# A four-layer graph network on one core: the last layer's diagonal turned by the identity, six more partial sums, and 30 unread products

### Which function is being tuned?

```python
deg = maximum((adj != 0).sum(-1), 1)          # adj: 4096 x 4096 of 0 and 1, symmetric, ones on the diagonal
h = maximum(layernorm(x), 0); x = x + L0(h)   # x: 4096 x 256; the same line for L1, L2, L3
# L0: A = adj + I; A scaled by rsqrt of its row sums on both sides;
#     leaky_relu(A @ concat(h[:2048] @ weightr, h[2048:] @ weightd) + bias)
# L1: adj scaled by its degrees on both sides; (A @ h) @ W1.T + b1
# L2: adj + I, scaled; tanh((A @ h) @ W2.T + b2)
# L3: a_norm = rsqrt(deg) * (adj + I) * rsqrt(deg); relu((a_norm @ h + h) @ W3 + b3)
```

### Which lines change?

Three things change. First, the diagonal of layer 3: VectorE now scales the normalized rows themselves by the degrees (`make_diag_part`, once per pair in the course of layer 2), GpSimd stores them, the queue loads them in layer 3, and TensorE adds them behind four of the seven products with four 128-column f32 products by the identity; GpSimd no longer patches layer 3's slabs. Second, the partial sums: six short ones in the first rows (two of them with two steps, two with four, two with six), each of which a later one of the same half continues from that step and adds into DRAM by an accumulating DMA; the ten later ones begin and end elsewhere, and the sum of all steps in the stream goes from 169 to 179. Third, the start: 30 products of 256 columns whose result nobody reads stand behind the first `input_product`, and the roots of the stream are taken by GpSimd instead of by Newton steps on VectorE, with the order of VectorE's work for a pair rearranged and fewer operations in `g`. Besides, two `conv` of layer 1's first step move behind the last fetch of layer 0, and the first swaps places with the second.

```diff
-LENGTHS = (8, 10, 12, 14, 14, 14, 20, 21, 28, 28)
+IDLE_TURNS = 30
+EARLY = ((7, 0, 0, 2), (7, 1, 0, 2), (6, 1, 0, 4), (5, 1, 0, 4), (4, 1, 0, 6), (3, 1, 0, 6))
+UNITS = EARLY + ((3, 0, 0, 8), (4, 0, 0, 10), (5, 0, 0, 12), (6, 0, 0, 14), (7, 0, 2, 16), (7, 1, 2, 16),
+                 (6, 1, 4, 22), (5, 1, 4, 24), (4, 1, 6, 27), (3, 1, 6, 30))
-CONV_TURN = {2: 1, 7: 2, 1: 3, 5: 4, 6: 5}
+CONV_TURN = {7: 1, 2: 2, 1: 3, 5: 4, 6: 5}
...
+            if u < len(EARLY) and at == UNITS[u][3]:
+                break
...
-                    copied_behind[min(j + 3, T - 1)].append(u)
+                    copied_behind[min(j + (2 if u < len(EARLY) else 3), T - 1)].append(u)
...
+            def load_diag_part(i):
+                sp.wait_ge(product_done, 7 * 2 * NC)
+                sp.wait_ge(diag_part_stored[i], 16)
+                sp.dma_start(diag_parts[:, i], diag_dram[i]).then_inc(diag_part_in[i], 16)
...
+            def rsqrt_var(i):
+                pool.wait_ge(pair_var_made, i + 1)
+                pool.tensor_tensor(root[:, 2:4], radicand[:, 2:4], power[:, 2:4], ALU.pow).then_inc(pair_root_made, 1)
+            def rsqrt_deg(i):
+                pool.wait_ge(deg_pair_made, i + 1)
+                pool.tensor_tensor(root[:, 0:2], radicand[:, 0:2], power[:, 0:2], ALU.pow).then_inc(deg_root_made, 1)
...
+                    if first > 0:
+                        before = [v for v in range(u) if UNITS[v][:2] == (ch, c)][0]
+                        pool.wait_ge(partial_stored[before % 2], 16 * (before // 2 + 1))
+                        pool.dma_start(partial_dram[ch - STREAMED, c], partial_out[:, u % 2, :], accum_op=ALU.add) \
+                            .then_inc(partial_stored[u % 2], 16)
...
             input_product(0)
+            for _ in range(IDLE_TURNS):
+                nc.tensor.matmul(partial_bank[:, 0:C], w_in[:, 0, 0, 0, 0:P], w_in[:, 0, 0, 0, :], start=True, stop=True)
...
-                if ends and layer == 3:
-                    pe.wait_ge(diag_made, i + 1)
-                    b = CHUNKS[layer - 1].index(CHUNKS[layer][i])
+                if ends and layer == 3 and k in DIAG_OF:
+                    pe.wait_ge(diag_part_in[i], 16)
                     for q in range(CT):
-                        for h in range(2):
-                            done = nc.tensor.matmul(bank[BANK_OF[k]][:, q * P:(q + 1) * P],
-                                                    t_at(layer, b)[:, T_PLACE[k], q, h, :],
-                                                    diags[i % 2][:, DIAG_OF[k], q, :],
-                                                    start=False, stop=(q == CT - 1 and h == 1), skip_group_check=(k == 6))
+                        done = nc.tensor.matmul(bank[BANK_OF[k]][:, q * P:(q + 1) * P], diag_part(i, k)[:, q, :], ident[:, :],
+                                                start=False, stop=(q == CT - 1), skip_group_check=(k == 6))
...
-            def pair_step(i, norm, weigh):
...
+            for i in range(T // 2):
+                lower_pair(i)
+                if i + 1 < T // 2:
+                    norm_pair(i + 1)
+                weigh_pair(i)
...
-            conv(0, 2)
-            conv(0, 7)
             scale(2 * NC - 2)
             t_both(NC - 2)
             fetch_pooled(7)
             add_update(2 * NC - 2)
+            conv(0, 7)
...
                     scale(2 * b + 1)
+                    if layer == 1 and i == 0:
+                        conv(0, 2)
...
+            def make_diag_part(b):
+                first = tile_of(2 * CHUNKS[2][b - 2 * NC])
+                dve.wait_ge(t_lo, 6 * b + 6)
+                for to, at in ((g_top, first), (g_low, first + H)):
+                    to = to.rearrange("p q (s m) -> p q s m", s=2)
+                    by = diag_scale[:, :, at:at + CT].rearrange("p s (q a) -> p s q a", a=1) ...
+                    last = V.tensor_tensor(to, to, by, ALU.mult)
+                after(last)
+                after(V.tensor_tensor(g_low[:, :, P:C], g_low[:, :, P:C], g_low[:, :, 0:P], ALU.subtract))
+                V.tensor_tensor(g_low[:, :, P:C], g_low[:, :, P:C], g_top[:, :, P:C], ALU.subtract).then_inc(diag_part_made, 1)
```

More of the change, by code:

```diff
@@ L74, in plan_partials @@
 def plan_partials():
-    halves = [(ch, 0) for ch in range(STREAMED, NCH)] + [(ch, 1) for ch in reversed(range(STREAMED, NCH))]
-    units = [(ch, c, n) for (ch, c), n in zip(halves[-len(LENGTHS):], LENGTHS)]
-    bursts, u, at = [], 0, 0
+    bursts, u = [], 0
+    at = UNITS[0][2]
     for j in range(T):
@@ L80, in plan_partials @@
         steps = []
-        while len(steps) < BURST and u < len(units) and at < min(units[u][2], there):
+        while len(steps) < BURST and u < len(UNITS) and at < min(UNITS[u][3], there):
             steps.append((u, at))
             at += 1
-        if u < len(units) and at == units[u][2]:
-            u, at = u + 1, 0
+            if u < len(EARLY) and at == UNITS[u][3]:
+                break
+        if u < len(UNITS) and at == UNITS[u][3]:
+            u += 1
+            at = UNITS[u][2] if u < len(UNITS) else 0
         bursts.append(steps)
-    assert u == len(units)
-    return units, bursts
+    assert u == len(UNITS)
+    return bursts
 def build(nc, x_in, adj, wr, wd, b0, w1t, b1, w2t, b2, w3, b3, out):
@@ L101, in build @@
         s_dram = nc.dram_tensor("s_slabs", (7, NC, P, SLAB), F8, kind="Internal").ap()
+        diag_dram = nc.dram_tensor("diagonal_parts", (NC, P, 2 * CT * C), F32, kind="Internal").ap()
         raw_dram = nc.dram_tensor("raw_blocks", (2, 2, P, SLAB), F8, kind="Internal").ap()
-        units, bursts = plan_partials()
-        first_left = {(ch, c): n for ch, c, n in units}
-        partial_dram = nc.dram_tensor("partial_sums", (len(units), P, CHUNK), F32, kind="Internal").ap()
+        bursts = plan_partials()
+        first_left = {(ch, c): n for ch, c, _, n in UNITS}
+        partial_dram = nc.dram_tensor("partial_sums", (NCH - STREAMED, KT, P, CHUNK), F32, kind="Internal").ap()
         field = sb("field", [P, 5 * REGION], F8)
@@ L193, in build, with diag_part @@
         bias = slots[:, 3:5].rearrange("p s a c -> p (s a) c")
[L194 to L199, removed]
+        diag_both = part(5 * CW, 2 * CW)
+        diag_parts = field[:, 2 * REGION:3 * REGION].bitcast(F32).rearrange("p (i n) -> p i n", i=NC)
+        DIAG_OF = {2: (0, 0), 6: (0, 1), 7: (1, 0), 3: (1, 1)}
+        def diag_part(i, k):
+            half, side = DIAG_OF[k]
+            return diag_parts[:, i].rearrange("p (t q c) -> p t q c", t=2, q=CT)[:, half, :, side * P:(side + 1) * P]
         ident = sb("ident", [P, P], F32)
@@ L278, in build @@
         streamed = sem("streamed")
+        pair_var_made = sem("pair_var_made")
+        pair_root_made = sem("pair_root_made")
+        deg_pair_made = sem("deg_pair_made")
+        deg_root_made = sem("deg_root_made")
         h_made = sem("h_made")
@@ L303, in build @@
         slab_patched = sem("slab_patched")
-        odd_made = sem("odd_made")
-        odd_diag_made = sem("odd_diag_made")
-        diag_made = sem("diag_made")
+        diag_part_made = sem("diag_part_made")
+        diag_part_stored = [sem(f"diag_part_stored{i}") for i in range(NC)]
+        diag_part_in = [sem(f"diag_part_in{i}") for i in range(NC)]
         product_done = sem("product_done")
@@ L341, in build @@
             for u, at in steps:
-                if at == units[u][2] - 1:
-                    copied_behind[min(j + 3, T - 1)].append(u)
+                if at == UNITS[u][3] - 1:
+                    copied_behind[min(j + (2 if u < len(EARLY) else 3), T - 1)].append(u)
         def patched_up_to(m):
-            return sum(1 for n in range(28, 28 + m + 1) if n >= 56 or product_named(n)[2] != 1)
+            return sum(1 for n in range(28, 28 + m + 1) if product_named(n)[2] != 1)
         def summed(g_, turn):
@@ L457, in _ @@
                     more(0)
+                    if layer == 3 and i == 0:
+                        load_diag_part(0)
                     if layer > 1 or i > 0:
@@ L467, in _ @@
                     more(4)
+                    if layer == 3 and i < NC - 1:
+                        load_diag_part(i + 1)
                     more(5)
@@ L496, in _ @@
             pool.wait_ge(pool_step, 2)
+            def rsqrt_var(i):
[4 more added lines that the diff above has]
+                pool.tensor_tensor(root[:, 0:2], radicand[:, 0:2], power[:, 0:2], ALU.pow).then_inc(deg_root_made, 1)
+            rsqrt_var(0)
             for j in range(T):
+                if j % 2 == 0 and j // 2 + 1 < T // 2:
+                    rsqrt_var(j // 2 + 1)
                 pool.wait_ge(a8_made, 2 * j + 2)
@@ L502, in _ @@
                 pool.tensor_tensor(at, at, ident2[:, :], ALU.subtract, saturate=False).then_inc(diag_added, 1)
+                if j % 2:
+                    rsqrt_deg(j // 2)
                 if j == T - 1:
@@ L507, in _ @@
                     pool.wait_ge(partial_copied, u + 1)
```

(124 more changed lines are left out.)

69 lines of the change are left out of this document (13 added, 56 removed).

### Where does the old version spend its time?

One profiled execution on the slowest core, in us unless ns is written; L12 is line 12 of the kernel. 1 busy time (PEld: TensorE's weight loads), 2 busy tenths in 40 slices (PEclk: granted clock), 3 DMA queues, 4 the chain that ended last, 5 costly groups with the idle time before them and its releaser, 6 DMA issues.

```text
span 969.2 us, 12334 instructions
## 1 busy us (share of the span) xinstructions
PE 925.6 (96%) x4838; PEld 469.4 (48%) x4838; DVE 519.6 (54%) x1221; ACT 317.6 (33%) x429; POOL 162.2 (17%) x182
## 2 busy tenths in 40 slices
PE   1789999999998999999999999999999999999996
PEld 1444555555444454555545454545545554554544
DVE  6655555556898767585756345462736350312314
ACT  5777776732543213130312122141313210100101
POOL 1011001023132101010111022121312132121100
PEclk9899999999999999999999999999999999999999
DMA  9999999966766575644362466353641556364411
GB/s 371 365 373 394 369 381 347 357 210 250 282 225 242 195 293 196 239 151 174 124 234 99 138 258 234 139 209 133 222 166 66 173 221 222 122 210 161 155 63 44
DMA packets 64826, 213.40 MB, mean 220 GB/s; under 512 B 4352, under 2 KB 43008, under 8 KB 44288
## 3 DMA queue, kind: packets, MB, share of 16 engines
q1 hardware_dynamic: 55904, 178.53, 50.9%
q0 software_dynamic: 5056, 30.41, 7.7%
q10 hardware_dynamic: 3808, 3.67, 1.1%
HBM read 159.65 MB, written 52.95 MB: 219 GB/s over the span
## 4 chain that ended last, share of the span: by engine, by line
PE 82%; DMA 7%; DVE 6%; ACT 3%; issue 1%; SPq 0%; POOL 0%; DVEq 0%; ACTq 0%
PE bank L801 58%; PE bank L651 14%; PE bank L751 6%; DMA arena<-in_adj 5%; ACT field L874 2%; PE bank L644 1%; PE bank L811 1%; DMA x_between_layers<-arena 1%; DVE arena L1171 1%; DMA field<-s_slabs 1%; PE bank L635 1%; DMA arena<-in_x 0%; DVE arena L1237 0%; PE bank L706 0%; DVE field L1100 0%
## 5 line engine op out<-in xcount | busy, mean ns | idle before, releaser
L801 PE MATMUL bank<-field 128*128 128x512 fp8e4 x2688 | 589.7, 379 | 0.1
L801 PEld LDWEIGHTS bank<-field 128*128 128x128 f16 x2688 | 262.0, 98 | 306.9 <-issue 1.1
L651 PE MATMUL bank<-field 128*128 128x512 fp8e4 x1024 | 232.6, 385 | 0.6 <-DVE pooled_unit L1144 0.6
L651 PEld LDWEIGHTS bank<-field 128*128 128x128 f16 x1024 | 101.7, 99 | 117.0 <-issue 7.6
L1268 DVE TENSOR_TENSOR arena<-bank,arena 128x512 f32<-128x512 f32 x48 | 33.1, 690 | 214.9 <-PE bank L811 97.8
L874 ACT ACTIVATE field<-arena,tiny 128x2048 fp8e4<-128x2048 f32 x64 | 127.9, 1999 | 30.2 <-DMA arena<-in_adj 30.0
L965 ACT ACTIVATE arena<-arena,pooled_unit 128x512 f16<-128x512 f32 x48 | 33.3, 718 | 179.2 <-DVE arena L1268 114.8
L959 ACT COPY arena<-bank 128x512 f32<-128x512 f32 x36 | 20.5, 585 | 212.8 <-PE bank L811 122.9
L925 ACT ACTIVATE arena<-arena,ln_bias,ln_scale 128x256 f32<-128x256 f32 x96 | 49.7, 589 | 67.1 <-DVE ln_bias L1199 67.1
L751 PE MATMUL bank<-slots,arena 128*128 128x256 f16 x576 | 67.0, 273 | 1.7 <-DVE arena L1273 1.7
L1273 DVE SCALAR_TENSOR_TENSOR arena<-arena,pooled_unit 128x512 f16<-128x512 f32 x48 | 35.7, 764 | 60.3 <-ACT arena L965 60.3
(11 more groups left out here) (117 smaller groups left out, 599.5 us busy)
## 6 DMA issues: line engine op xcount, KB each, us to landing
arena<-in_adj SPq DMA_DIRECT2D x64, 1024.0 KB, 7.0
field<-s_slabs SPq DMA_DIRECT2D x60, 1024.0 KB, 4.9
s_slabs<-field POOLq DMA_DIRECT2D x24, 1024.0 KB, 4.8
x_between_layers<-arena SPq DMA_DIRECT2D x24, 512.0 KB, 3.2
arena<-x_between_layers SPq DMA_DIRECT2D x24, 512.0 KB, 5.2
arena<-in_x SPq DMA_DIRECT2D x8, 512.0 KB, 4.9
s_slabs<-field SPq DMA_DIRECT2D x4, 1024.0 KB, 6.6
raw_blocks<-field SPq DMA_DIRECT2D x4, 1024.0 KB, 10.7
```

Source lines behind the costliest of these rows:

```text
L651: done = nc.tensor.matmul(bank_[:, :], g[:, j, s, c * P:(c + 1) * P], columns(ch, j), start=(first and s == 0), stop=(last and s == 1))
L801: done = nc.tensor.matmul(bank[BANK_OF[k]][:, :], t_at(layer, b)[:, T_PLACE[k], q, h, :], rhs[:, CHUNKS[layer - 1][b] * CT + q, :], start= ...
```

### What were the times without the change?

| what | value |
|---|---|
| median of three timed runs | 975.77 us |
| the profiled execution: its time, its span | 971.04 us, 969.2 us |
| TensorE products busy | 925.6 us, 96% of the span, 4838 instructions |
| VectorE, ScalarE, GpSimd busy | 519.6, 317.6, 162.2 us |
| mean granted TensorE clock | 0.989 |
| chain that ended last, by engine | TensorE 82%, DMA 7%, VectorE 6%, ScalarE 3% |

### Faster or slower?

About level: a run takes 0.28% more time than it did.

The changed kernel is slower by 0.28%: 976.48 us against 973.75 us, medians of 20 runs each, ratio 1.0028 with a 95% interval from 1.0019 to 1.0037. The profiled execution spans 972.7 us instead of 969.2.

What follows compares the result with a forecast made beforehand. It took TensorE as the limit from 84.57 us on. Terms: -4.3 (work behind the stream) + 0 (stream) + 1 (border) - 3 (layer 3) = -6 us, so 969.5 us, between 961 and 976.

Steps and rivals of the forecast that it cites:

- The stream itself: about 0: Layer 0's stream: 3.0 us less saturated work against early `g` 2 to 5 us later and a start 1 to 2 us better.
- a shorter start: Start of layer 0's stream: a shorter root and a warmer clock, worth 1 to 2 us.
- the lock: Layer 0's first rows: ScalarE waits for each early sum before converting and copying transposed rows; early `g` 2 to 5 us later.
- my strongest way to a slower kernel: Early sums lock ScalarE, GpSimd and TensorE, saturated stretch 12 us later, f32 instructions 0.15 us each: 981 us; slower 0.14.
- Ten more steps inside the stream: Layer 0: ten steps of 0.432 us moved into the stream leave 4.3 us less TensorE work behind it.
- The border: Layers 0 to 1: moved `conv` bring the last fetch forward, but products and last `g` wait: +1 us beyond work saved.
- Layer 3, "-3 us": Layer 3's diagonal: 224 products of 17.0 us go, 64 f32 products of 14 us come, so -3 us.
- The 30 unread products: Start of the kernel: the 30 products fit in the wait for the first `g`.
- The scaling of the rows on VectorE and their loads: Layer 3's new diagonal: scaling the rows and the loads hide behind the products.

### Why was the prediction wrong?

The forecast was 6 us less, 969.5 us. The kernel became 0.28% slower (976.48 us, 973.75 before). The steps of the sum, beside what the two profiled executions show, which lie 3.5 us apart:

| step | forecast, us | in the traces, us |
|---|---|---|
| the stream of layer 0, to its end | 0 | +3.45 |
| work taken from behind the stream, up to the fetch of chunk 3 | -4.3, there and later | -0.85 |
| from that fetch to the first projection of layer 1, with the moved conversions | +1 | +0.34 |
| layers 1 and 2 | 0 | -0.35, cause open |
| a wait of TensorE at the start of layer 3 | not named | -0.85 |
| the diagonal of layer 3 | -3 | +1.76 |

Three steps failed, by 3.4 to 4.8 us each: the stream, the saved work behind it, and the diagonal.

**The main cause: the early sums held up the conversion of the matrix.** Six short partial sums end in the first six row tiles, one in each. ScalarE converts the matrix in order, and its program puts the copy of a sum that ends at row tile j behind the conversion of row tile j + 2. TensorE, which begins a pair of row tiles only when that pair is converted and its `g` is made, and which now has 42 instead of 25 steps of partial sums ahead of row tile 10, has not finished that sum by then. So ScalarE stands still with pieces of the matrix already landed, and the copy of the next transposed rows, which TensorE needs in the middle of its pair, stands behind it. ScalarE's waits in the first 110 us, before (who waits, for whom: us in total, times, longest; L874 converts the matrix, L895 copies a finished partial sum, L651 is TensorE's products of layer 0):

```profile
ACT field L874 <- DMA arena<-in_adj: 18.0, 25, 2.2
...
ACT arena L895 <- PE bank L651: 0.5, 1, 0.5
```

and after (the same as L891, L912 and L669):

```profile
ACT arena L912 <- PE bank L669: 13.6, 6, 4.4
ACT field L891 <- DMA arena<-in_adj: 13.4, 14, 1.9
```

The wait for TensorE's sums grew from 0.5 to 13.6 us. TensorE's products of the normalized rows then wait 1.98 us in each of the first three pairs, as the timeline after shows:

```profile
27.95 1.82 PE L662 MATMUL bank<-slots 128*128 128x256 f16 x12 [1.98 <-DVE slots L1056]
...
41.46 1.69 PE L662 MATMUL bank<-slots 128*128 128x256 f16 x12 [1.98 <-DVE slots L1056]
...
56.54 1.48 PE L662 MATMUL bank<-slots 128*128 128x256 f16 x12 [1.98 <-DVE slots L1056]
```

Piece 16 of the matrix's 64, the first of its second quarter, is converted behind the last of the six copies, at 63.72 us instead of 56.38. ScalarE's timeline before:

```profile
56.38 2.00 ACT L874 ACTIVATE field<-arena,tiny 128x2048 fp8e4<-128x2048 f32 x1 [1.29 <-DMA arena<-in_adj]
```

and after:

```profile
63.24 0.58 ACT L912 COPY arena<-bank 128x512 f32<-128x512 f32 x1 [2.10 <-PE bank L669]
63.72 2.00 ACT L891 ACTIVATE field<-arena,tiny 128x2048 fp8e4<-128x2048 f32 x1
```

The last piece starts at 210.25 instead of 203.18 us: 7 us lost in the first quarter and never regained, since the chain of waits then runs over the matrix's transfers and conversions, up to 179.25 us. With the old plan of the sums put back alone, piece 16 started at 55.80 us and the kernel took 971.35 us instead of 976.48, 0.21% less than the kernel before (ratio 0.9979, 0.9965 to 0.9993). With the transfers of the early sums all but removed and the waits kept, piece 16 started at 63.74 us and the kernel took 976.35 us; so it is not the traffic. That ScalarE's waits pass the delay on to the conversion is read from the trace; no run kept the early products and moved their copies alone.

**"The stream itself: about 0."** The mechanism was foreseen, the size was not. I put the delay of the early rows at 2 to 5 us against 3 us of saved work and 1 to 2 us of a shorter start. The conversion fell 7 us behind, the fifth pair of row tiles began 5.7 us later (77.75 instead of 72.01 us), and the stream's end moved by 3.45 us (the transpose ahead of its last row tile at 222.10 instead of 218.65 us). The saved work counts only where TensorE is the limit; I had it as the limit from 84.57 us on, as before the change, and after it that holds only from 179.25 us. The copy of the transposed rows, the second half of the lock, I named but gave no price of its own. The shorter start is worth less than the 1 to 2 us I gave it: with the old sums and all else new, the same transpose stands at 218.05 us, 0.6 us earlier than before the change. The lock was also my strongest way to a slower kernel, with 12 us of delay, 0.15 us for each f32 instruction and 981 us, whose sum I did not write out; it came with 7 us, and the f32 instructions took 0.11 us (0.89 us for eight).

**Ten more steps inside the stream, so 4.3 us less behind it.** True of TensorE, false of the time. Between the end of chunk 3 and the first products of layer 1, TensorE is busy nearly all the time (73.1 of the 75 us from 225 to 300 us before) and yet not the limit: the chain of waits there goes over VectorE, ScalarE and the transfers of x. The chain before already had that, and I read it as TensorE's to the end of layer 0:

```profile
237.43 1.29 DVE arena L1237 x2
...
248.12 11.29 DMA x_between_layers<-arena
...
303.89 1.29 DVE arena L1237 x2
```

In the trace before, the way from the fetch of chunk 3 (237.43 us) to layer 1's first projection (350.57) is 113.1 us; after, with 8 of the 10 steps less in it, 353.51 - 240.03 = 113.5 us. With the old sums it is 350.30 - 236.84 = 113.5 us, with the two conversions back in their old place 113.9 us, with 20 extra products (4.3 us) put into chunk 4 114.2 us. The saved work turned into waits of TensorE, from 6.4 us to 10.2 us between the stream's end and layer 1. Only the two steps taken from chunk 3 itself, 0.9 us, lay on the path: that is the difference between 3.45 us at the stream's end and 2.60 us at the fetch. So of the 4.3 us, 0.85 came.

**The border, "+1 us beyond the work saved".** Two `conv` of layer 1 moved behind the last fetch of layer 0. Right that this shortens the wait for the fetch (3.85 us before, 1.54 after) and that the conversions then are waited for (4.39 us). Moving them made no difference that the runs show: put back, the kernel took 977.31 us (ratio to the kernel before 1.0036, 1.0017 to 1.0055, against 1.0028), and the way from the fetch of chunk 3 to layer 1 stayed as long. Both places lie on the same chain of VectorE.

**Layer 3, "-3 us".** The new products were priced well (at 0.11 us for one f32 instruction, which none of my rows showed), the old ones were not. I took 17.0 us from the busy time of the old group; but a group's busy time holds the overlap of its first and last product with the neighbours. The timeline before shows it: eight old products are busy for 0.61 us, of which the chain counts 0.45.

```profile
926.03 0.61 PE L811 MATMUL bank<-arena,field 128*128 128x128 f16 x8
```

So the old products took 28 x 0.45 = 12.6 us in all; the new four f32 products take 0.89 us, 16 x 0.89 = 14.2 us (14 were forecast), 1.6 us more instead of 3 less. No run changed the diagonal alone, but the traces agree: from the last projection of layer 2 to the projection near the end the kernel before takes 218.18 us, and all five kernels with the new diagonal take 219.47 or 219.48; behind it 0.45 us more go. The new diagonal also gives something back that I did not name: before, VectorE made the diagonal matrices for 1.89 us just ahead of what the last projection of layer 2 needs, and TensorE waited 0.68 us there; without them that wait is gone, and 0.85 us come back. So the diagonal's net cost, by the two traces, is about 0.9 us.

The Trainium skill, in "FP8 and Floating Point Precision", section "TensorE Precision Notes", states that true FP32 takes four passes through the array. The chains of this case agree: 0.89/4 = 0.22 us for one f32 product against 0.45/8 = 0.056 us for one f16 product of the same 128 columns, four times as much.

**What held.** The 30 unread products fit into the wait for the first `g`, as forecast: they end at 20.97 us, and TensorE's work on the first pair begins at 21.86 us. The scaling of the rows on VectorE and their loads hide behind the products: between 360 and 964 us TensorE has no wait.

### What carries over to other kernels?

An engine that is busy nearly all the time need not be the limit of that stretch: before work is taken off it, look at which engine the chain of waits names there, and count as gain only what lies on that chain. Work that fills an early gap of one engine should not put a wait into the program of another that feeds it in order: here ScalarE's 13.6 us of waiting with six copies went with a conversion that fell 7 us behind and did not catch up. The price of a short group of products is its piece in the chain, not its busy time.

### What was not expected of the hardware?

With the 30 unread products ahead of it, the first row pair ran at another granted clock. Before, after 5.81 us of idling, it was 0.50 of full speed from 24 to 28 us (the level of 1.2 GHz), and the first 16 products of layer 0 took 5.41 us; after the change, after 0.88 us of idling, it was 1.00 from 22 to 26 us (2.4 GHz), and they took 3.62 us. But the clock falls again: after the next wait, of 1.98 us, it was 0.50 from 30 to 32 us, and between 25 and 50 us it was 0.86, against 0.84 before. In the kernel before, the chain runs over the matrix's transfers there, so the 1.8 us need not show in the time; no run changed the unread products alone.

A wait can cost TensorE more than its own length: behind a wait of 2.28 us in layer 0 the next fifty products took 12.64 us (granted clock 0.87 from 274 to 287 us), and 10.96 us in the kernel with 20 products added, where that wait is gone (1.00 from 277 to 288 us).

What the roots on GpSimd, the rearranged order of VectorE's work and the unread products each gave of the 0.2% that remains with the old sums was not told apart.
